# A macaron layer block of eight experts: the last batch's routing runs three tiles earlier from a buffer of its own, and TensorE transposes the identity 26 and 20 times in two idle stretches

## The chip, the cores and the metric

The kernel runs on one core of a Trainium2 chip. The metric is the device time of one execution in microseconds; before the change its median over three runs is 846.33 us (846.28 to 849.0). TensorE, VectorE, ScalarE, GpSimd and SyncE are called by these names or, as in the profile, PE, DVE, ACT, POOL and SP.

## What is computed

```python
x = x + 0.5 * ffn(layernorm(x))     # 4096 tokens of 128 numbers
x = x + attention(layernorm(x))     # 8 sequences of 512, 16 heads of 8
x = x + 0.5 * ffn(layernorm(x))

def ffn(x):                          # 8 experts, the best 2 for each token
    scores = x @ Wr + br
    _, topk_idx = jax.lax.top_k(scores, 2)
    weights = softmax over the two chosen scores
    for i in range(8):
        h = relu(xi @ W1[i] + b1[i])         # 128 -> 512
        out += (h @ W2[i] + b2[i]) * weights[..., i]
```

All of it is float32.

## The kernel before

Every token is computed for its two experts only. Tokens of one expert are gathered into tiles of 128 rows; there are `NT` = 71 tiles in each of the two feed-forward layers.

**Front.** Four chunks of x are normalized (by ScalarE, then by VectorE). TensorE's `front` turns four blocks of 128 tokens at a time (L1171), multiplies them by the router's weights (L1176) and turns the scores back (L1182). VectorE picks the two experts of each token and works out the slots; 32 steps of comparisons on POOL, DVE and ACT and small matmuls (L1193) then build the slot map, and one matmul (L1198) hands out each tile's expert number. TensorE next waits for `experts_known` and for the first gathered rows (`xs_in`).

**First layer's tiles.** POOL gathers the rows of each tile (L724). PE turns a tile (L1204), multiplies by the first weights (L1213), and after ACT and DVE have applied relu to two of four parts each, by the second weights (L1224). In iteration n PE does `turn(n + 2)`, `up(n + 1)`, `down(n)`.

**Attention.** Eight sequences; while sequence b is in attention, POOL and the others do the second layer's normalization, router and row placement for the sequence before it. For each of the eight batches of 512 tokens POOL sends the normalized rows to their experts' regions in `x_slots` with 8 indirect DMAs (`send`, L668). The rows lie in the buffer `xr`, which all batches share, and `sent` counts the DMAs that landed.

**Second layer's tiles.** Again 71 iterations (`turn2`, `up2`, `down2` on PE; `fetch2`, which copies an expert's weights of the first matmul, and `hidden2` on ACT; `turned2`, `hidden2`, `result2` on DVE). SP loads the rows (L835); POOL scatters each tile's result to `y_rows` (L773), one indirect DMA a tile. `ys2` has `DEEP` = 7 places, so `result2(n)` waits for the scatter of tile n - 7. Tiles 0 to 40 (`EARLY_TILES` = 41) hold whole tiles of the first six batches, and can run before the last two batches are placed. The last two batches are finished between these tiles, by code that is written by iteration number on each engine. For batch `NB - 2` that is `places` and one `send` in each of POOL's iterations 2 to 9. For batch `NB - 1` it is, in this order: attention's output (PE n = 5, DVE n = 6), the moments (DVE n = 7, 8), the power -1/2 (POOL m = 8), `shift2` (DVE n = 13), `normalize_last` (ACT n = 13 and 15, four ACTIVATEs each, into `xr`), `turn_n` and `route` (PE n = 16, 17), the top two (DVE n = 18 to 21), `choose` (POOL m = 22), `rank_of` (PE n = 25), `places` (POOL m = 26), eight `send`s (POOL m = 27 to 34) and the lists of the late tiles (DVE n = 29 to 36).

Two waits of this stage matter here:

```python
if j == 0:
    act.wait_ge(shifted_ready, BY_ACT * 4 // CT + 3)
    act.wait_ge(sent, 16 * TOPK * BT * (NB - 1))
...
if n in (0, EARLY_TILES):
    sp.wait_ge(lists, 1 if n == 0 else 2)
    sp.wait_ge(sent, 16 * TOPK * BT * (EARLY_BATCHES if n == 0 else NB))
```

The first is in ACT's `normalize_last`: it may not overwrite `xr` before all sends of batch `NB - 2` have landed. The second is in SP's `load_tiles`: tile 41 is loaded when all sends of all batches have landed. Each engine works in order, so what stands behind a wait on its engine is held too.

Of the kernel before, what the change touches and what calls it, by code (L numbers as in the profile page):

```python
# [29 lines left out]
P = 128  # L30
# [26 lines left out]
BY_ACT = 2  # L57
HOTS = 4
# [39 lines left out]
def build(nc, x_in, wr_in, br_in, experts, wqkv_in, wo_in, bqk_in, bvo_in, out):  # L98
    with ExitStack() as ctx:
# [178 lines left out]
        w_up2 = xn[:].rearrange("p t d -> p (t d)")[:, 0:AHEAD * W2_AT].rearrange("p (a n) -> p a n", a=AHEAD)  # L278
        xsT2 = sb("xsT2", [P, 2, P])
# [216 lines left out]
        def _(pool):  # L496
# [166 lines left out]
            def send(b, pairs=range(TOPK * BT)):  # L663

                wait_alone(pool, filled, 16 * BT * (b + 1), pool_waited)
                for i in pairs:
                    j, t = i // BT, i % BT
                    nc.gpsimd.indirect_dma_start(  # L668
                        x_slots, bass.IndirectOffsetOnAxis(ap=dest[:, j, t:t + 1], axis=0),
                        xr[:, j, t, :], None).then_inc(sent, 16)  # L670

            def name_rows(b):

                pool.wait_ge(sent, 16 * TOPK * BT * b)
                nc.gpsimd.tensor_copy(xr[:, :, :, D:D + 1].rearrange("p j t o -> p j (t o)"),
                                      ids[:, :, BT * b:BT * b + BT]).then_inc(xr_ready, 1)
# [75 lines left out]
            for m in range(NT):  # L752
                if m == 2:
                    places(NB - 2)
                if 2 <= m < 10:
                    send(NB - 2, (m - 2,))
                if m == 8:
                    pool.wait_ge(var2_ready, NB)
                    nc.gpsimd.tensor_tensor(rstd2[:], var_eps2[:], neg_half[:, 0:BT], ALU.pow).then_inc(rstd2_ready, 1)
                if m == 12:  # L760
                    name_rows(NB - 1)
                if m == 22:
                    choose(NB - 1)
                if m == 26:
                    places(NB - 1)
                if m == 27:
                    pool.wait_ge(xr_first, NB)
                    pool.wait_ge(xr_ready, 2 * NB)
                if 27 <= m < 35:
                    send(NB - 1, (m - 27,))  # L770

                pool.wait_ge(y_sb, done(NT + m))
                nc.gpsimd.indirect_dma_start(  # L773
                    y_rows, bass.IndirectOffsetOnAxis(ap=row_to[:, m:m + 1], axis=0),
                    ys2[:, m % DEEP, :], None).then_inc(y_out[m % DEEP], 16)
# [147 lines left out]
        def _(act):  # L923
# [73 lines left out]
            def normalize_last(j):  # L997

                if j == 0:
                    act.wait_ge(shifted_ready, BY_ACT * 4 // CT + 3)  # L1000
                    act.wait_ge(sent, 16 * TOPK * BT * (NB - 1))
                for t in range(BT):
                    last = nc.scalar.activation(xr[:, j, t, 0:D], x[:, BT * (NB - 1) + t, :], ACT.Identity,
                                                bias=shift2[:, t:t + 1], scale=rstd2[:, t:t + 1])
                last.then_inc(xr_ready if j else xr_first, 1)
# [132 lines left out]
            for n in range(NT):  # L1138
                if n == 1:
                    rank_out(NB - 2)  # L1140
                elif n == 4:
                    turn_attn_out(NB - 1)
                elif n == 13:
                    normalize_last(0)
                elif n == 15:
                    normalize_last(1)
                elif n == 17:
                    nT_out(NB - 1)
                elif n == 26:
                    rank_out(NB - 1)  # L1150
                elif n == 38:
                    act.wait_ge(gap2_ready, 1)
                    nc.scalar.activation(gap2[:], gap2[:], ACT.Exp).then_inc(gap2_exp, 1)
                if n + 2 < NT:
                    fetch2(n + 2)
                if n + 1 < NT:
                    hidden2(n + 1)

        @block.tensor
        def _(pe):  # L1160
# [4 lines left out]
            def front():  # L1165
# [32 lines left out]
                nc.tensor.matmul(ps_expert, expert_at[:], ident[:], start=True, stop=True).then_inc(expert_ps, 1)  # L1198

# [60 lines left out]
            def turn_n(b):  # L1260
                pe.wait_ge(xr_first, b + 1)
                for j in range(BT):
                    mm = nc.tensor.transpose(ps_spare[:, j * P:(j + 1) * P], xr[:, 0, j, 0:D], ident[:])
                mm.then_inc(nT_ps, 1)
# [181 lines left out]
            pe.wait_ge(consts, 1)  # L1446
            pe.wait_ge(router_in, 32)
            front()
            pe.wait_ge(experts_known, 1)
# [45 lines left out]
            for n in range(NT):  # L1495
# [11 lines left out]
                elif n == 16:  # L1507
                    pe.wait_ge(o_sb, NB)
                    turn_n(NB - 1)
                elif n == 17:  # L1510
                    route(NB - 1)
                elif n == 25:
                    pe.wait_ge(route_sb, NB)
                    rank_of(NB - 1)
# [7 lines left out]
        def _(dve):  # L1522
# [495 lines left out]
            for n in range(NT):  # L2018
# [8 lines left out]
                elif n == 13:  # L2027
                    dve.wait_ge(rstd2_ready, NB)
                    nc.vector.scalar_tensor_tensor(shift2[:], meanvar2[:, :, 0], -1.0, rstd2[:], ALU.mult, ALU.mult).then_inc(shifted_ready, 1)
                elif 18 <= n < 22:  # L2030
                    for m in range(3 * (n - 18), 3 * (n - 18) + 3):
                        top2(NB - 1, m)
                elif 29 <= n < 29 + LATE_STEPS:
                    late_lists(n - 29)
# [43 lines left out]
```

## Time and profile before

| | |
|---|---|
| median of 3 runs | 846.33 us |
| profiled execution, whole time | 846.98 us |
| its span, first to last instruction | 845.2 us |
| mean granted TensorE clock | 0.961 |
| PE busy | 770.2 us, 91% |
| DVE, ACT, POOL busy | 75%, 64%, 50% |

The whole time of the profiled execution is 1.8 us more than its span, and 0.65 us more than the median. The granted clock is a share of 2.4 GHz, so 0.50 is 1.2 GHz. Stages by the trace's clock: front and slot map to about 67 us, first layer's tiles 73 to about 235 us, attention to 677 us, second layer's tiles 677 to 830 us, then the last results are added and stored.

### The profile page before, as it was taken

To read this page: it belongs to the slowest core of one execution; us is meant where nothing else is said; L and a number is where in the kernel's file an instruction comes from. 1 tells how busy PE (TensorE), PEld (TensorE's weight loads), DVE (VectorE), ACT (ScalarE), POOL (GpSimd) and SP (SyncE) were. 2 spreads that over 40 slices of the span, in tenths; PEclk is the share of its full clock that TensorE was granted. 3 is DMA by queue.
4 is the path that set the end of the run, shared out by engine and by line. 5 is a ranking of instruction groups with operands and counts; after the bars stand their busy time and mean duration, and the time that the engine had idled before them with its cause. 6 is when DMAs were issued, how large, how long until landed. Compare 5 with 4: busy or idle time off the path is not lost.

```text
span 845.2 us, 19678 instructions
## 1 busy us (share of the span) xinstructions
PE 770.2 (91%) x5042; PEld 535.2 (63%) x5042; DVE 637.1 (75%) x1911; ACT 543.6 (64%) x1181; POOL 421.5 (50%) x568
## 2 busy tenths in 40 slices
PE   3546999999999999999999999999999897998993
PEld 1215998999854555555555555555555387997993
DVE  6784565687688788888898897888888354684687
ACT  3274777666566766766666667767666766675771
POOL 5086667744074524663754743530513347575542
PEclk9856999999999999999999999999999998999997
DMA  8991435622165262463542733624531312222274
GB/s 330 285 226 51 120 83 174 160 62 56 50 198 135 76 206 77 148 170 81 183 132 83 214 100 94 197 56 154 138 109 50 93 49 75 68 83 74 75 235 154
DMA packets 104859, 107.89 MB, mean 128 GB/s; under 512 B 9890, under 2 KB 85026, under 8 KB 102658
## 3 DMA queue, kind: packets, MB, share of 16 engines
q1 hardware_dynamic: 96130, 88.59, 35.9%
q0 software_dynamic: 8640, 18.24, 7.6%
q8 instruction: 42, 0.69, 0.4%
q14 instruction: 47, 0.39, 0.2%
HBM read 42.29 MB, written 53.94 MB: 114 GB/s over the span
## 4 chain that ended last, share of the span: by engine, by line
PE 81%; DVE 8%; issue 4%; ACT 3%; POOL 2%; DMA 2%; DVEq 0%; ACTq 0%; SPq 0%; POOLq 0%
PE psum L1339 15%; PE psum L1351 14%; PE psum L1330 14%; PE psum L1213 8%; PE psum L1224 7%; PE psum L1242 7%; PE psum L1255 6%; PE psum L1287 2%; DVE neg_max L1882 1%; ACT tile_row L1100 1%; PE psum L1176 1%; PE psum L1204 1%; PE psum L1291 1%; PE psum L1304 1%; PE psum L1233 1%
## 5 line engine op out<-in xcount | busy, mean ns | idle before, releaser
L1882 DVE TENSOR_REDUCE neg_max<-psum 128x1 f32<-128x512 f32 x512 | 331.4, 684 | 49.8 <-PE psum L1330 48.9
L1048 ACT ACTIVATE xn<-psum 128x512 f32<-128x512 f32 x512 | 276.1, 596 | 119.5 <-PE psum L1339 117.2
L1339 PE MATMUL psum<-qx,kx 128*128 128x512 f32 x512 | 227.0, 448 | 1.4 <-ACT xn L1048 0.9
L1330 PE MATMUL psum<-kx,qx 128*128 128x512 f32 x512 | 206.9, 404 | 2.8 <-DVE neg_max L1882 1.9
L1339 PEld LDWEIGHTS psum<-qx,kx 128*128 128x128 f32 x512 | 95.6, 188 | 131.0 <-ACT xn L1048 108.5
L1351 PE MATMUL psum<-xn,vx 128*32 128x512 f32 x1024 | 136.4, 605 | 0.7 <-ACT xn L1048 0.7
L1330 PEld LDWEIGHTS psum<-kx,qx 128*128 128x128 f32 x512 | 96.7, 189 | 26.2 <-DVE neg_max L1882 12.4
L773 POOL DMA_INDIRECT y_rows<-ys,row_to x71 | 69.7, 982 | 62.8 <-DVE ys L1798 53.2
L724 POOL DMA_INDIRECT xs<-xn_rows,token x71 | 67.8, 955 | 36.3 <-PE psum L1204 17.8
L1242 PE MATMUL psum<-xsT,xn 128*128 128x128 f32 x568 | 78.0, 282 | 4.9 <-issue 4.3
L1224 PE MATMUL psum<-w_all,hT 128*128 x568 | 77.2, 279 | 1.1 <-issue 1.1
L1213 PE MATMUL psum<-xsT,w_up 128*128 128x128 f32 x568 | 77.0, 280 | 0.2 <-issue 0.2
L1255 PE MATMUL psum<-w_all,hT 128*128 x568 | 77.1, 280 | 0.1
L1242 PEld LDWEIGHTS psum<-xsT,xn 128*128 128x128 f32 x568 | 71.4, 197 | 5.5 <-issue 4.5
L668 POOL DMA_INDIRECT x_slots<-xr,dest x64 | 62.3, 974 | 24.2 <-issue 20.5
L988 ACT ACTIVATE hT<-psum,xn 128x128 f32<-128x128 f32 x142 | 44.4, 364 | 45.7 <-PE psum L1242 43.5
L566 POOL DMA_INDIRECT rows<-y_slots,slot_now x64 | 61.3, 958 | 23.8 <-issue 17.3
L1224 PEld LDWEIGHTS psum<-w_all,hT 128*128 128x128 f32 x568 | 70.0, 193 | 4.6 <-issue 2.6
L1213 PEld LDWEIGHTS psum<-xsT,w_up 128*128 128x128 f32 x568 | 70.7, 196 | 1.1 <-issue 1.0
L1255 PEld LDWEIGHTS psum<-w_all,hT 128*128 128x128 f32 x568 | 70.7, 195 | 0.3 <-issue 0.2
L958 ACT ACTIVATE hT<-psum,w_up 128x128 f32<-128x128 f32 x142 | 44.3, 363 | 40.2 <-PE psum L1213 40.1
L1749 DVE TENSOR_SCALAR hT<-psum,w_up 128x128 f32<-128x128 f32 x142 | 43.3, 346 | 34.3 <-PE psum L1213 33.9
(240 smaller groups left out, 941.3 us busy)
## 6 DMA issues: line engine op xcount, KB each, us to landing
x_slots<-unfilled SPq DMA_DIRECT2D x32, 576.0 KB
qk_rows<-q_parts SPq DMA_DIRECT2D x16, 512.0 KB
qk_rows<-k_parts SPq DMA_DIRECT2D x16, 512.0 KB
qx<-qk_rows SPq DMA_DIRECT2D x32, 256.0 KB
kx<-qk_rows SPq DMA_DIRECT2D x32, 256.0 KB
rows<-x_slots SPq DMA_DIRECT2D x71, 72.0 KB
w_all<-in_experts SPq DMA_DIRECT2D x8, 578.0 KB, 11.4
y_slots<-ys SPq DMA_DIRECT2D x71, 64.0 KB
```

Of the source, the lines that this page charges most:

```text
L668: nc.gpsimd.indirect_dma_start(x_slots, bass.IndirectOffsetOnAxis(ap=dest[:, j, t:t + 1], axis=0), xr[:, j, t, :], None).then_inc(sent, 16)
L724: nc.gpsimd.indirect_dma_start(xs[:, t % XS_DEEP, :], None, xn_rows, bass.IndirectOffsetOnAxis(ap=token[:, t:t + 1], axis=0)).then_inc(xs_ ...
L773: nc.gpsimd.indirect_dma_start(y_rows, bass.IndirectOffsetOnAxis(ap=row_to[:, m:m + 1], axis=0), ys2[:, m % DEEP, :], None).then_inc(y_out ...
L1048: nc.scalar.activation(probs[:, c % 2, j, :], ps_st[place], ACT.Exp, scale=HD ** -0.5).then_inc(exp_sb, 1)
L1213: mm = nc.tensor.matmul(ps_h[b][c], w_up[:, n % AHEAD, c * P:(c + 1) * P], xsT[:, b, :], start=True, stop=True)
L1224: mm = nc.tensor.matmul(ps_y[b], hT[:, b, c, :], w_all[:, one(e), W2_AT + c * D:W2_AT + (c + 1) * D].rearrange("p e n -> p (e n)"), start= ...
L1242: mm = nc.tensor.matmul(ps_h[b][c], w_up2[:, n % AHEAD, c * P:(c + 1) * P], xsT2[:, b, :], start=True, stop=True)
L1255: mm = nc.tensor.matmul(ps_y[b], hT2[:, b, c, :], w_all[:, one(e), W2_AT + c * D:W2_AT + (c + 1) * D].rearrange("p e n -> p (e n)"), start ...
L1330: nc.tensor.matmul(bank, qx[:, g, j, c * P:(c + 1) * P], kx[:, g, j, :], start=True, stop=True).then_inc(s_ps, 1)
L1339: nc.tensor.matmul(ps_st[place], kx[:, g, j, c * P:(c + 1) * P], qx[:, g, j, :], start=True, stop=True).then_inc(st_ps, 1)
L1351: mm = nc.tensor.matmul(ps_acc[32 * j:32 * j + 32, :], vx[:, c, J * g + j, :], probs[:, c % 2, j, :], start=(c == 0 and g % SHARE == 0), s ...
L1882: nc.vector.tensor_reduce(neg_max[:, g % 2, j, c:c + 1], bank, AX.X, ALU.max, negate=True).then_inc(s_max, 1)
```

## The change

Four things are changed.

1. A view `xr_last` of the end of `xn` (1152 of its 4096 numbers in a partition) holds the last batch's rows in place of `xr`. `xn` held the exponentials of attention and now also holds `w_up2` in its first 2576 numbers; the two don't overlap. The waits for `sent` in `normalize_last` and in `name_rows` are gone.
2. All steps of batch `NB - 1` from the power -1/2 on are written three iterations earlier.
3. `normalize_last` works in four pieces of two ACTIVATEs, in ACT's iterations 11, 12, 16 and 17; the first two give `xr_first`.
4. `keep_clock` transposes the identity, 26 times ahead of the router's first wait and 20 times between the slot map's last matmul and the first tile, into `ps_xsT`, where nobody reads it before it is written again.

```diff
+WARM = (26, 20)
...
+        xr_last = xn[:].rearrange("p t d -> p (t d)")[:, TT * D - TOPK * BT * ROW:TT * D].rearrange("p (j t n) -> p j t n", j=TOPK, t=BT)
...
+                part = xr_last if isinstance(b, int) and b == NB - 1 else xr
                 for i in pairs:
                     j, t = i // BT, i % BT
                     nc.gpsimd.indirect_dma_start(
                         x_slots, bass.IndirectOffsetOnAxis(ap=dest[:, j, t:t + 1], axis=0),
-                        xr[:, j, t, :], None).then_inc(sent, 16)
+                        part[:, j, t, :], None).then_inc(sent, 16)
 
             def name_rows(b):
 
-                pool.wait_ge(sent, 16 * TOPK * BT * b)
-                nc.gpsimd.tensor_copy(xr[:, :, :, D:D + 1].rearrange("p j t o -> p j (t o)"),
+                nc.gpsimd.tensor_copy(xr_last[:, :, :, D:D + 1].rearrange("p j t o -> p j (t o)"),
                                       ids[:, :, BT * b:BT * b + BT]).then_inc(xr_ready, 1)
...
-                if m == 8:
+                if m == 5:
                     pool.wait_ge(var2_ready, NB)
...
-                if m == 22:
+                if m == 19:
                     choose(NB - 1)
-                if m == 26:
+                if m == 23:
                     places(NB - 1)
-                if m == 27:
+                if m == 24:
                     pool.wait_ge(xr_first, NB)
                     pool.wait_ge(xr_ready, 2 * NB)
-                if 27 <= m < 35:
-                    send(NB - 1, (m - 27,))
+                if 24 <= m < 32:
+                    send(NB - 1, (m - 24,))
...
-            def normalize_last(j):
-
-                if j == 0:
+            def normalize_last(i):
+
+                j = i // 2
+                if i == 0:
                     act.wait_ge(shifted_ready, BY_ACT * 4 // CT + 3)
-                    act.wait_ge(sent, 16 * TOPK * BT * (NB - 1))
-                for t in range(BT):
-                    last = nc.scalar.activation(xr[:, j, t, 0:D], x[:, BT * (NB - 1) + t, :], ACT.Identity,
+                for t in range(2 * (i % 2), 2 * (i % 2) + 2):
+                    last = nc.scalar.activation(xr_last[:, j, t, 0:D], x[:, BT * (NB - 1) + t, :], ACT.Identity,
                                                 bias=shift2[:, t:t + 1], scale=rstd2[:, t:t + 1])
-                last.then_inc(xr_ready if j else xr_first, 1)
+                if i % 2:
+                    last.then_inc(xr_ready if j else xr_first, 1)
...
-                elif n == 13:
-                    normalize_last(0)
-                elif n == 15:
-                    normalize_last(1)
-                elif n == 17:
+                elif 11 <= n < 13:
+                    normalize_last(n - 11)
+                elif 16 <= n < 18:
+                    normalize_last(n - 14)
+                elif n == 14:
                     nT_out(NB - 1)
...
+            def keep_clock(times):
+
+                for _ in range(times):
+                    nc.tensor.transpose(ps_xsT, ident[:], ident[:])
+
...
             pe.wait_ge(consts, 1)
+            keep_clock(WARM[0])
             pe.wait_ge(router_in, 32)
             front()
+            keep_clock(WARM[1])
             pe.wait_ge(experts_known, 1)
...
-                elif n == 16:
+                elif n == 13:
                     pe.wait_ge(o_sb, NB)
                     turn_n(NB - 1)
-                elif n == 17:
+                elif n == 14:
                     route(NB - 1)
-                elif n == 25:
+                elif n == 22:
                     pe.wait_ge(route_sb, NB)
                     rank_of(NB - 1)
...
-                elif n == 13:
+                elif n == 10:
                     dve.wait_ge(rstd2_ready, NB)
...
-                elif 18 <= n < 22:
-                    for m in range(3 * (n - 18), 3 * (n - 18) + 3):
+                elif 15 <= n < 19:
+                    for m in range(3 * (n - 15), 3 * (n - 15) + 3):
                         top2(NB - 1, m)
-                elif 29 <= n < 29 + LATE_STEPS:
-                    late_lists(n - 29)
+                elif 26 <= n < 26 + LATE_STEPS:
+                    late_lists(n - 26)
```

On ScalarE, in the second layer's tiles, this stands in a row before, from the copy of tile 14's weights on (`xn<-w_all` is `fetch2`, `hT<-psum,xn` is `hidden2`):

```order
L979 ACTIVATE xn<-w_all 128x644
L988 ACTIVATE hT<-psum,xn 128x128 [waits y_ps,w_up_sb,h_ps]
L988 ACTIVATE hT<-psum,xn 128x128
L1003 ACTIVATE xr<-x,shift,rstd 128x128 [waits sent,shifted_ready]
L1003 ACTIVATE xr<-x,shift,rstd 128x128 x3
L975 TENSOR_LOAD expert
L975 ISA x2
L979 ISA [waits y_sb]
```

And this in the changed kernel, from the copy of tile 12's weights on:

```order
L981 ACTIVATE xn<-w_all 128x644
L990 ACTIVATE hT<-psum,xn 128x128 [waits y_ps,w_up_sb,h_ps]
L990 ACTIVATE hT<-psum,xn 128x128
L1005 ACTIVATE xn<-x,shift,rstd 128x128 [waits shifted_ready]
L1005 ACTIVATE xn<-x,shift,rstd 128x128
L977 TENSOR_LOAD expert
L977 ISA x2
L981 ISA [waits y_sb]
L981 ACTIVATE xn<-w_all 128x644
L990 ACTIVATE hT<-psum,xn 128x128 [waits y_ps,w_up_sb,h_ps]
L990 ACTIVATE hT<-psum,xn 128x128
L1005 ACTIVATE xn<-x,shift,rstd 128x128 x2
```

The wait for `sent` is gone, the normalization stands two tiles earlier, and it is split over two tiles.

On GpSimd, before, the last batch's `choose` and the row of scatters ahead of its sends (`y_rows<-ys` is the scatter of one tile's result):

```order
L773 DMA y_rows<-ys,row_to 17408x128 [waits y_sb] x3
L675 COPY xr<-ids 128x8 [waits sent]
L773 DMA y_rows<-ys,row_to 17408x128 [waits y_sb] x10
L635 COPY before_b<-before_b 128x8 [waits top_step,rank_ps]
L636 TENSOR_TENSOR chosen<-choice 128x32
L640 TENSOR_TENSOR before_b<-before_b,chosen 128x8 [waits before_first,chosen_ready]
L640 TENSOR_TENSOR before_b<-before_b,chosen 128x8 [waits chosen_ready] x3
L773 DMA y_rows<-ys,row_to 17408x128 [waits y_sb] x4
L655 TENSOR_TENSOR place<-rank,region 128x32 [waits rank_sb]
```

And the same place in the changed kernel:

```order
L775 DMA y_rows<-ys,row_to 17408x128 [waits y_sb] x3
L677 COPY xn<-ids 128x8
L775 DMA y_rows<-ys,row_to 17408x128 [waits y_sb] x7
L637 COPY before_b<-before_b 128x8 [waits top_step,rank_ps]
L638 TENSOR_TENSOR chosen<-choice 128x32
L642 TENSOR_TENSOR before_b<-before_b,chosen 128x8 [waits before_first,chosen_ready]
L642 TENSOR_TENSOR before_b<-before_b,chosen 128x8 [waits chosen_ready] x3
L775 DMA y_rows<-ys,row_to 17408x128 [waits y_sb] x4
L657 TENSOR_TENSOR place<-rank,region 128x32 [waits rank_sb]
```

Seven scatters instead of ten stand between `name_rows` and `choose`; the four behind `choose` stay.

On TensorE the changed kernel begins like this:

```order
L1206 MATMUL psum<-ident 128x128 [waits consts]
L1206 MATMUL psum<-ident 128x128 x25
L1174 MATMUL psum<-ident,xn 128x128 [waits xnT_sb,xn_ready,router_in]
L1174 MATMUL psum<-ident,xn 128x128 x3
L1174 MATMUL psum<-ident,xn 128x128 [waits xnT_sb,xn_ready]
```

The first two rows are new, ahead of the router's first transposes. The other 20 stand directly behind the one matmul that reads `expert_at` and ahead of the first tile's transpose.

## Rows read from the trace of the kernel before

**Rows 1.** The page: the chain that ended last, share of the span by engine.

```profile
PE 81%; DVE 8%; issue 4%; ACT 3%; POOL 2%; DMA 2%; DVEq 0%; ACTq 0%; SPq 0%; POOLq 0%
```

**Rows 2.** Timeline of ACT around 708 us: start, duration, what, [idle before, releaser].

```profile
705.61 0.63 ACT L988 ACTIVATE hT<-psum,xn 128x128 f32<-128x128 f32 x2 [0.52 <-PE psum L1242]
710.36 1.65 ACT L1003 ACTIVATE xr<-x,shift,rstd 128x128 f32<-128x128 f32 x4 [4.12 <-DMA x_slots<-xr,dest]
```

**Rows 3.** Timeline of PE: turns of tiles 15, 16, 19, 40, 41, 42, `down2(13)`, `turn_n`.

```profile
706.30 0.27 PE L1233 MATMUL psum<-ident,rows 128*128 128x128 f32 x1
...
707.30 1.06 PE L1255 MATMUL psum<-w_all,hT 128*128 x8
708.20 0.27 PE L1233 MATMUL psum<-ident,rows 128*128 128x128 f32 x1
...
718.89 0.60 PE L1263 MATMUL psum<-ident,xr 128*128 128x128 f32 x4
...
722.61 0.31 PE L1233 MATMUL psum<-ident,rows 128*128 128x128 f32 x1
...
763.02 0.27 PE L1233 MATMUL psum<-ident,rows 128*128 128x128 f32 x1
...
769.06 0.47 PE L1233 MATMUL psum<-ident,rows 128*128 128x128 f32 x1 [3.98 <-DMA rows<-x_slots]
...
772.61 0.27 PE L1233 MATMUL psum<-ident,rows 128*128 128x128 f32 x1
```

**Rows 4.** Timeline of DVE: the last batch's variance.

```profile
697.67 0.17 DVE L1842 TENSOR_SCALAR var_eps<-meanvar 128x4 f32<-128x4 f32 x1
```

**Rows 5.** Timeline of POOL: a send; scatters of tiles 13, 21, 22, 25, 26; the last send.

```profile
696.80 0.96 POOL L668 DMA_INDIRECT x_slots<-xr,dest  x1 [0.30 <-issue]
...
714.41 0.95 POOL L773 DMA_INDIRECT y_rows<-ys,row_to  x1 [0.30 <-issue]
...
732.89 0.96 POOL L773 DMA_INDIRECT y_rows<-ys,row_to  x1 [0.94 <-DVE ys L1798]
...
736.24 1.00 POOL L773 DMA_INDIRECT y_rows<-ys,row_to  x1 [0.45 <-issue]
...
740.57 0.96 POOL L773 DMA_INDIRECT y_rows<-ys,row_to  x1 [0.79 <-DVE ys L1798]
...
744.68 1.02 POOL L773 DMA_INDIRECT y_rows<-ys,row_to  x1 [0.79 <-DVE ys L1798]
...
763.98 0.97 POOL L668 DMA_INDIRECT x_slots<-xr,dest  x1 [0.30 <-issue]
```

**Rows 6.** Timeline of the first 20 us: POOL's last constant, PE's first work.

```profile
6.74 0.13 POOL L532 IOTA partition<- 128x1 f32 x1
...
13.86 1.09 PE L1171 MATMUL psum<-ident,xn 128*128 128x128 f32 x4 [13.86 <-ACT xn L929]
```

**Rows 7.** Chain that ended last, the router's first rounds: start, duration, what.

```profile
15.20 1.12 PE psum L1171 x4
16.32 1.81 PE psum L1176 x2
18.12 0.59 PE psum L1171 x4
18.71 0.95 PE psum L1176 x2
```

**Rows 8.** Timeline of PE between the slot map and the third tile.

```profile
66.93 0.58 PE L1198 MATMUL psum<-ident,expert_at 128*1 128x128 f32 x2
...
73.02 0.45 PE L1204 MATMUL psum<-ident,xs 128*128 128x128 f32 x1 [5.50 <-DMA xs<-xn_rows,token]
...
74.17 0.47 PE L1204 MATMUL psum<-ident,xs 128*128 128x128 f32 x1 [0.71 <-DMA xs<-xn_rows,token]
...
79.78 1.06 PE L1213 MATMUL psum<-xsT,w_up 128*128 128x128 f32 x8
```

**Rows 9.** Windows: stretch, length, busy time of each engine, granted clock, DMA.

```profile
79.00:80.00 1.00, 1.00 (x8) 1.00 (x8) 0.13 (x1) 0.75 (x2) 0.92 (x1) 0.77 0.27 66
...
710.00:711.00 1.00, 0.00 (x0) 0.00 (x0) 0.00 (x0) 0.64 (x2) 0.69 (x2) 0.97 0.51 131
```

More of the change, by code:

```diff
@@ L1142, in _ @@
                     turn_attn_out(NB - 1)
-                elif n == 13:
-                    normalize_last(0)
-                elif n == 15:
-                    normalize_last(1)
-                elif n == 17:
+                elif 11 <= n < 13:
[3 more added lines that the diff above has]
+                elif n == 14:
                     nT_out(NB - 1)
-                elif n == 26:
+                elif n == 23:
                     rank_out(NB - 1)
@@ L1261, in turn_n @@
                 pe.wait_ge(xr_first, b + 1)
+                part = xr_last if isinstance(b, int) and b == NB - 1 else xr
                 for j in range(BT):
-                    mm = nc.tensor.transpose(ps_spare[:, j * P:(j + 1) * P], xr[:, 0, j, 0:D], ident[:])
+                    mm = nc.tensor.transpose(ps_spare[:, j * P:(j + 1) * P], part[:, 0, j, 0:D], ident[:])
                 mm.then_inc(nT_ps, 1)
```

## The prediction

> **What bounds the kernel now.** I read the page first, for the engine on the chain that ended last: PE holds 81% of it [rows 1]. So what is gained must be time in which PE stood still, or worked at half its clock, while the chain went through something else. I then went through the chain in order of time in the two places that the diff touches, and through each engine's timeline there. In the second layer's tiles PE stops twice. In the front it works at half rate twice.
>
> *The first stop.* ACT waits 4.12 us for a DMA into `x_slots` before its four ACTIVATEs of `normalize_last` [rows 2]. These stand ahead of the copy of tile 15's weights, so PE starts turn 16 at 708.20 and gets to turn 19 only at 722.61 [rows 3]: 14.4 us for three tiles.
>
> *The second stop.* Turn 40 is at 763.02; turn 41 waits 3.98 us for its rows, which SP loads when the last send has landed, and stands at 769.06 [rows 3]. Turn 42 follows at 772.61, 3.55 us later instead of 1.90 (turn 15 to turn 16).
>
> *The front.* The router's first round takes 1.12 and 1.81 us for what takes 0.59 and 0.95 us afterwards [rows 7]. These durations are those of 1.2 GHz, and then of 2.4 GHz. From turn 1 at 74.17 to tile 2's up at 79.78 PE does two ups, a down and two turns in 5.6 us [rows 8]; the granted clock comes up inside the window from 79 to 80 us, at a mean of 0.77, so at about 79.5 [rows 9].
>
> **Part 1, the first stop.** Without the wait for `sent`, ACT's normalization waits for `shift2` alone. I follow that chain. POOL's scatter of tile 5 and the send ahead of it are issued without a gap from what stands before them, and the power now comes between them, in iteration 5, behind send 3, which ends at 696.80 + 0.96 = 697.76 [rows 5]. The variance is ready at 697.67 + 0.17 = 697.84 [rows 4]. So POOL hardly waits there. ACT's iteration 11 begins two tiles ahead of the end of `hidden2(13)` (below), at 706.24 - 2 x 1.90 = 702.4. That leaves 4.6 us for the power and for `shift2`, two small operations. No wait is left on this path.
>
> ACT now does two ACTIVATEs in each of two tiles, 1.65 / 2 = 0.83 us each time [rows 2]. It has 0.52 us to spare in a tile [rows 2], so it runs 0.31 us late after one and 0.62 us after both. Who waits for that: `hidden2(13)` ends at 705.61 + 0.63 = 706.24, and the down that reads it starts at 707.30 [rows 2, 3]. The 1.06 us between them cover 0.62. I cost the split at nothing; if that cover were gone, it would cost 0.6 us twice.
>
> What stays is `turn_n` and `route` with the copy it waits for: from `turn_n` to turn 19 PE takes 722.61 - 718.89 = 3.72 us, 1.82 more than a tile [rows 3]. In the changed kernel both stand at tiles 15 and 16. Turn 19 comes at 708.20 + 3 x 1.90 + 1.82 = 715.7 instead of 722.61. **Gain 6.9 us.** This holds the half clock behind the stop too.
>
> **Part 2, the second stop.** PE wants turn 41 at 763.02 + 1.90 - 6.9 = 758.0. When is it loaded? This is POOL's chain, which the first stop hid. POOL is behind PE here, as each of eight iterations holds a send and a scatter, so I add up its own work from the scatter of tile 13 at 714.41 [rows 5]. This one doesn't move, as POOL was working through its queue up to it.
>
> - Five scatters more at 1.27 us (0.97 and a gap of 0.30): tile 18 at 720.8.
> - `choose` between tiles 21 and 22 took 736.24 - 732.89 = 3.35 us with one scatter [rows 5]: tile 19 at 724.1.
> - Three scatters: tile 22 at 727.9.
> - `places` between tiles 25 and 26 took 744.68 - 740.57 = 4.11 us [rows 5]: tile 23 at 732.0.
> - Eight sends with their scatters: 763.98 - 744.68 = 19.30 us [rows 5] to the last send, which so starts at 751.3.
> - From its start to turn 41: 769.06 - 763.98 = 5.08 us [rows 3, 5], landing and SP's load: 756.4.
>
> Rows for turn 41 are there 1.6 us before PE wants them. PE reaches tile 41 6.9 us earlier; POOL's last send is 12.7 us earlier. **Gain 769.06 - 758.0 - 6.9 = 4.1 us, and 3.55 - 1.90 = 1.65 us of half clock behind it, together 5.8 us.** `result2(38)` needs the scatter of tile 31, which starts 1.3 us behind the last send, at 752.6; if its landing takes no more than the 5.08 us that a send needs with the load behind it, it is there by 757.7, before 758. `rank_of` needs the end of `choose`, at about 720.8 + 3.35 = 724.1 at the latest, in PE's iteration 22, at 715.7 + 5 x 1.90 = 725.2. All that follows to the end moves along.
>
> **Part 3, 26 transposes.** The trace has no run of transposes without other work. Their price at 1.2 GHz is bounded by 0.22 us in a stream (1.12 us for four [rows 7], less 0.23 of run-out) and by 0.47 us for one alone [rows 8]. They write one place but depend on nothing, as the four of the router's round; I take 0.22. From 6.87, when POOL's last constant is written, they take 5.7 us, to 12.6, and less if the clock comes up on the way. PE's first work is at 13.86 [rows 6], so nothing is held up. At 0.47 they would end at 19.1 and hold the router 5.2 us.
>
> Does the clock hold? It rose after 5.3 us of work at 74.17 to 79.5 [rows 8, 9], and by 18.12 after 2.9 us from 15.20 [rows 7]. It fell 2.5 us after PE's last work: turn 16 ended at 708.20 + 0.27 = 708.47, and the window from 710 to 711 has a mean of 0.97, so about 710.94 [rows 3, 9]. Between the last transpose and 13.86 lie 1.3 to 3 us, and then one short group. At full clock the round that starts at 15.20 ends at 15.20 + 0.59 + 0.95 = 16.7 instead of 18.12 [rows 7], with the same rhythm behind: 1.4 us. If the clock falls again ahead of 15.20, the gain is 0. Between these ends I take half, **0.7 us**, as the gap's upper end is past the 2.5 us.
>
> **Part 4, 20 transposes.** L1198 ends at 67.5 [rows 8]. 20 x 0.22 = 4.4 us end at 71.9, before turn 0 at 73.02 [rows 8]. At full clock: turn 1 still at 74.17 (its rows set it), tile 0's up (0.90, 708.20 - 707.30 [rows 3]) to 75.2, relu 0.63 [rows 2], turn 2 when its rows land, like turn 1 some 1.2 us behind the one before, at 75.4, tile 1's up to 76.4, tile 0's down to 77.3, tile 2's up at 77.45 instead of 79.78: 2.3 us. The gap to turn 0 is 1.1 to 2 us, shorter than the 2.5 us. Ends 0 and 2.3; I take **2.3 us**. PE is the chain from there to attention, so it carries.
>
> **The sum.** 846.98 us (profiled execution, whole) - 6.9 - 5.8 - 0.7 - 2.3 = 831.3 us. The median of the runs is 0.65 us lower than the profiled one; I leave that inside the range.
>
> **The rivals.**
>
> *A: the transposes don't raise the clock.* Then parts 3 and 4 give nothing: 846.98 - 12.7 = 834.3. For it: no stretch here shows transposes alone doing it. Against it: up to 18.12 only 1.8 us of PE's work had been matmuls (from 16.32), with 1.1 us of transposes in front [rows 7], and the clock came up, sooner than anywhere else. The Trainium skill ("TensorE: Matmul & The Clock Gate", Part 4: PE-mode transpose) says that transpose-mode work doesn't count as busy for the clock in the same way; by that rule it is 834.3 us, and the router's first round speaks, weakly, against the rule.
>
> *B: the clock comes up and falls again before the work starts, in both places.* Same time, 834.3, for another reason; the windows would show 1.00 for a stretch ahead of turn 0.
>
> *C: a wait remains at tile 41.* If POOL is 1.6 us or more behind my sum, PE waits for the excess; with a stop over 2.5 us the clock falls too and costs 1.65. A stop of 2.5 us gives 831.3 + 2.5 + 1.65 = 835.5. For it: the cover is small and the chain long. Against: its terms are measured rows.
>
> *D: slower.* The transposes may not stream. With a price p each, the first 26 have 13.86 - 6.87 = 7.0 us and the 20 have 5.5 us [rows 6, 8]. Beyond it they push the router and the first tile. 46p - 12.5 is equal to part 1 and 2's 12.7 at p = 0.55 us; at 0.6 us the time is 849.4. The highest price in the trace is 0.47 us for one alone [rows 8], and that would give 843.4.
>
> **How the numbers follow.** The stops go and at least one place keeps its clock: 0.60, of it most at 830 to 833. A and B together 0.27, at 834.3. C 0.10, 832 to 837. D and anything as slow 0.03. Likeliest is 831.3. The range holds the sum with both clock gains whole and the median's offset (829.9, down to 829) and on the upper side A, B and most of C, to 836.5. About 0.3% (2.5 us) is what a measurement can tell from no change here. All but D and its like are faster by more than that: faster 0.97, same 0.01, slower 0.02.
>
> **What would show it.** Right: no wait of ACT before L1005; PE's windows full from 690 on and clock 1.00 until 826; turn 19 of the second layer 6.9 us sooner against turn 16; no idle time, or under 1 us, before turn 41; `x_slots` sends without gaps; granted clock 1.00 at turn 0, and the first L1174 group at 0.6 us. Wrong: idle time with a DMA into `x_slots` or `y_rows` as releaser; L1206 above 0.25 us each; the clock at 0.50 at 75 us.

## The result, and the profile after

| | before | after |
|---|---|---|
| median | 847.16 us (4 runs, 846.28 to 849.0) | 834.18 us (4 runs, 832.12 to 836.1) |
| profiled execution, whole | 846.98 us | 832.12 us |
| its span | 845.2 us | 830.4 us |
| mean granted clock | 0.961 | 0.968 |
| PE busy | 770.2 us, 91% | 773.2 us, 93% |

The ratio is 0.9844, 95% interval 0.981 to 0.9877: 13.0 us faster. The time lies inside the range, 2.9 us above the point. The profiled execution is the fastest of the four, so its trace shows the change at its best.

The page, the chain that ended last by engine (answers to [rows 1]):

```profile
PE 84%; DVE 7%; ACT 3%; issue 3%; DMA 1%; POOL 1%; DVEq 0%; ACTq 0%; POOLq 0%
```

**The two stops.** The windows of the second layer's tiles (stretch, length, busy time of PE, weight loads, DVE, ACT, POOL, clock, DMA):

```profile
700.00:710.00 10.00, 9.69 (x87) 9.50 (x86) 5.19 (x23) 7.45 (x19) 7.56 (x9) 1.00 0.31 93
...
750.00:760.00 10.00, 10.00 (x90) 9.79 (x89) 6.81 (x31) 7.39 (x18) 7.56 (x9) 1.00 0.31 93
```

PE's timeline gives the turns of tiles 16, 19 and 41, with `turn_n` (L1272) and `route` (L1278); answers to [rows 3]:

```profile
704.03 0.60 PE L1272 MATMUL psum<-ident,xn 128*128 128x128 f32 x4
...
706.84 1.06 PE L1278 MATMUL psum<-wr,nT 128*128 128x8 f32 x8 [0.31 <-ACT nT L997]
707.75 0.31 PE L1241 MATMUL psum<-ident,rows 128*128 128x128 f32 x1
...
713.48 0.27 PE L1241 MATMUL psum<-ident,rows 128*128 128x128 f32 x1
...
755.76 0.27 PE L1241 MATMUL psum<-ident,rows 128*128 128x128 f32 x1
```

From 690 to 810 PE stands for 0.31 us, ahead of `route`, at a granted clock of 1.00. Turn 0 of this layer moved too (676.82 to 674.55; 1.88 of these 2.27 us are there by tile 2's up of the first layer), so I count from it. Turn 19 stands 713.48 - 674.55 = 38.93 us behind it, before 722.61 - 676.82 = 45.79: 6.86 us less. Turn 41: 81.21 and 92.24, 11.03 us less. Turn 44 (761.77 and 776.71), past the half clock of the second stop: 12.67 us less.

ACT (answers to [rows 2]) has no wait ahead of the normalization L1005, and no DMA as releaser:

```profile
700.07 0.87 ACT L1005 ACTIVATE xn<-x,shift,rstd 128x128 f32<-128x128 f32 x2
...
701.96 0.88 ACT L1005 ACTIVATE xn<-x,shift,rstd 128x128 f32<-128x128 f32 x2
```

POOL (answers to [rows 4, 5]): the power, which DVE's variance releases, the scatters of tiles 13, 19 and 23, the last send:

```profile
695.66 1.05 POOL L761 TENSOR_TENSOR rstd<-var_eps,neg_half 128x4 f32<-128x4 f32 x1 [0.17 <-DVE var_eps L1853]
...
712.23 0.95 POOL L775 DMA_INDIRECT y_rows<-ys,row_to  x1 [0.30 <-DVE ys L1809]
...
721.87 1.00 POOL L775 DMA_INDIRECT y_rows<-ys,row_to  x1 [0.45 <-DVE ys L1809]
...
729.84 1.02 POOL L775 DMA_INDIRECT y_rows<-ys,row_to  x1 [0.79 <-DVE ys L1809]
...
749.12 0.96 POOL L671 DMA_INDIRECT x_slots<-xn,dest  x1 [0.30 <-issue]
```

The last send starts at 749.12. With the 5.08 us that it took before until turn 41, the rows are there at 754.2, and PE wants them at 755.76: a cover of 1.56 us.

**The front and the first tiles.** PE's timeline, with the 26 and the 20 transposes (L1206), the router's turns (L1174), the tiles' turns (L1212), ups (L1221) and down (L1232); answers to [rows 6, 8]:

```profile
6.92 5.81 PE L1206 MATMUL psum<-ident 128*128 128x128 f32 x26 [6.92 <-POOL partition L534]
13.71 0.63 PE L1174 MATMUL psum<-ident,xn 128*128 128x128 f32 x4 [0.98 <-issue]
15.20 0.66 PE L1174 MATMUL psum<-ident,xn 128*128 128x128 f32 x4 [0.86 <-ACT xn L931]
...
65.67 0.58 PE L1201 MATMUL psum<-ident,expert_at 128*1 128x128 f32 x2
66.18 4.53 PE L1206 MATMUL psum<-ident 128*128 128x128 f32 x20
71.78 0.31 PE L1212 MATMUL psum<-ident,xs 128*128 128x128 f32 x1 [1.07 <-DMA xs<-xn_rows,token]
72.83 0.33 PE L1212 MATMUL psum<-ident,xs 128*128 128x128 f32 x1 [0.74 <-DMA xs<-xn_rows,token]
73.03 1.13 PE L1221 MATMUL psum<-xsT,w_up 128*128 128x128 f32 x8
...
74.30 1.90 PE L1221 MATMUL psum<-xsT,w_up 128*128 128x128 f32 x8
75.99 1.92 PE L1232 MATMUL psum<-w_all,hT 128*128 x8
...
77.90 1.06 PE L1221 MATMUL psum<-xsT,w_up 128*128 128x128 f32 x8
```

The chain of the router's second round (answers to [rows 7]) and the clock (answers to [rows 9]):

```profile
15.86 0.95 PE psum L1179 x2
16.81 0.59 PE psum L1174 x4
```

```profile
70.00:71.00 1.00, 0.71 (x4) 0.31 (x2) 0.00 (x0) 0.44 (x1) 0.69 (x2) 0.50 0.20 66
71.00:72.00 1.00, 0.22 (x1) 0.14 (x1) 0.00 (x0) 0.00 (x0) 0.70 (x2) 0.98 0.02 4
...
74.00:75.00 1.00, 1.00 (x7) 0.87 (x6) 0.80 (x3) 0.62 (x2) 0.92 (x1) 0.73 0.21 66
75.00:76.00 1.00, 1.00 (x7) 1.00 (x7) 0.01 (x1) 0.74 (x1) 0.69 (x2) 0.50 0.26 74
```

In this execution the front held 2.4 GHz: the round at 15.20 is over at 16.81 instead of 18.12, and L1201 stands at 65.67 instead of 66.93, 1.26 us sooner. Ahead of the first tile the clock came up at about 71.0, behind 4.5 us that held transposes and nothing else; in the kernel before it reads 0.50 there until 79. It was there for the first up (1.13 us for eight), fell at about 74.5, and came back ahead of 77.90. The second up and the first down ran at 1.2 GHz. From L1201 to tile 2's up it is 12.23 us, before 12.85.

So parts 1 and 2 are in the trace as forecast. The clock is kept in the front, and ahead of the first tile only as far as the first up. What the transposes are worth on average, one trace can't tell.

### The profile page after: what moved, and what is told of

It is laid out like the page before. It is cut to its first block, busy times and chain, and to the rows that moved or that the text cites. A ratio compares the mean times of both kernels' runs of the same rounds, so it can differ in the third digit from the quotient of the medians.

```text
span 830.4 us, 19768 instructions
## 1 busy us (share of the span) xinstructions
PE 773.2 (93%) x5088; PEld 539.1 (65%) x5088; DVE 637.1 (77%) x1911; ACT 542.9 (65%) x1181; POOL 421.2 (51%) x568
## 4 chain that ended last, share of the span: by engine, by line
PE 84%; DVE 7%; ACT 3%; issue 3%; DMA 1%; POOL 1%; DVEq 0%; ACTq 0%; POOLq 0%
PE psum L1348 16%; PE psum L1360 14%; PE psum L1339 14%; PE psum L1221 8%; PE psum L1250 8%; PE psum L1232 7%; PE psum L1263 7%; PE psum L1296 2%; DVE neg_max L1893 2%; ACT tile_row L1103 1%; PE psum L1212 1%; ACT tile_row L1101 1%; PE psum L1241 1%; PE psum L1179 1%; PE psum L1300 1%
## 5 line engine op out<-in xcount | busy, mean ns | idle before, releaser
L1232 PE MATMUL psum<-w_all,hT 128*128 x568 | 77.5, 280 | 1.0 <-issue 1.0
L1221 PE MATMUL psum<-xsT,w_up 128*128 128x128 f32 x568 | 76.1, 277 | 0.1
L1250 PE MATMUL psum<-xsT,xn 128*128 128x128 f32 x568 | 75.5, 276 | 0.6 <-ACT xn L981 0.6
L1232 PEld LDWEIGHTS psum<-w_all,hT 128*128 128x128 f32 x568 | 70.1, 193 | 4.5 <-issue 2.4
L1221 PEld LDWEIGHTS psum<-xsT,w_up 128*128 128x128 f32 x568 | 69.7, 193 | 1.1 <-issue 0.9
L1250 PEld LDWEIGHTS psum<-xsT,xn 128*128 128x128 f32 x568 | 69.1, 192 | 1.1 <-DVE xsT L1792 0.8
L671 POOL DMA_INDIRECT x_slots<-xr,dest x56 | 54.5, 973 | 21.7 <-issue 18.0
```

Source lines behind the costliest of these rows:

```text
L1221: mm = nc.tensor.matmul(ps_h[b][c], w_up[:, n % AHEAD, c * P:(c + 1) * P], xsT[:, b, :], start=True, stop=True)
L1232: mm = nc.tensor.matmul(ps_y[b], hT[:, b, c, :], w_all[:, one(e), W2_AT + c * D:W2_AT + (c + 1) * D].rearrange("p e n -> p (e n)"), start= ...
L1250: mm = nc.tensor.matmul(ps_h[b][c], w_up2[:, n % AHEAD, c * P:(c + 1) * P], xsT2[:, b, :], start=True, stop=True)
```

## The experiments

*My theory:* the two stops are 12.7 us. The transposes do raise the clock, but it falls again in the idle time behind them, so as placed they give next to nothing. *Rivals:* they don't raise it and the gain seen is chance; or they are worth 2 to 3 us and the stops less than 12.7; or the half clock behind the stop comes from the split and the order, not from the stop. Kernels of one group share a chip and the runs of the kernel before; each was profiled in one execution. In the edits below `WARM` counts the transposes ahead of the router and ahead of the first tile.

### First chip: which transposes count (before: 847.64 us, 11 runs)

The changed kernel again, and with each place alone or none:

```diff
-WARM = (26, 20)
+WARM = (0, 0)     # and (26, 0), (0, 20)
```

> The changed kernel again, on the chip of the three below and with their runs of the kernel before, as its runs so far lie between 832.1 and 836.1 us. Theory S (the stops carry the gain: 12.7 us from the last batch's earlier steps and buffer, 1.3 from the 26 transposes, 0.6 from the 20, by the trace of the changed kernel): 13 to 15 us under the kernel before. Theory C (the clock carries more than the trace of one execution shows): the same number, it is the split among the next three that differs.

> Changed kernel with 0 and 0 transposes. Theory S: 12.7 us under the kernel before, about 834.3 for a before of 847; the router's first round is back at 1.1 and 1.8 us and turn 0 of the first layer near 73.0. Theory C: less than 11 us under the kernel before, the difference to the changed kernel over 3.5 us. A third theory, that the transposes cost what they bring: same time as the changed kernel within 0.5 us.

> Changed kernel with 26 and 0 transposes. Theory S: 1.3 us under the kernel with none, all of it up to the router's end (the slot map's last matmul ends 1.3 us sooner than before). Theory C: 1.4 us or more and more behind it. If the clock falls again ahead of 15.2 us in some executions, the median gain is under 1 us and the spread wide.

> Changed kernel with 0 and 20 transposes. Theory S: 0.6 us under the kernel with none, as the clock comes up and falls again while only turns 0 and 1 run (1.00 at 72 to 74 us, 0.50 at 75 to 77). Theory C, and my forecast: 2.3 us, the clock at 1.00 from turn 0 on. By chance of when the clock changes it may lie anywhere from 0 to 2.3 us in one execution.

| transposes | median | ratio, interval | profiled: L1201 | L1201 to tile 2's up |
|---|---|---|---|---|
| 26, 20 | 835.18 us | 0.985 [0.9837, 0.9863] | 67.27 | 11.82 |
| none | 835.08 us | 0.9852 [0.9839, 0.9865] | 66.86 | 12.74 |
| 26, 0 | 834.34 us | 0.9844 [0.9831, 0.9857] | 68.14 | 11.85 |
| 0, 20 | 836.1 us | 0.9865 [0.9851, 0.988] | 67.43 | 13.15 |

Without any transpose the change gives 847.64 - 835.08 = 12.6 us, the sum of parts 1 and 2. With both it gives 12.5, so the third theory's number holds too: placed like this, the transposes bring no more than they cost. All four intervals overlap. In all eleven traces of kernels that have the buffer and the move, turn 44 of the second layer stands 87.2 to 87.5 us behind turn 0, in the kernel before 99.89. Of the two places apart, the 26 come out 0.7 and 0.9 us faster ((0, 0) to (26, 0); (0, 20) to (26, 20)), the 20 come out 1.0 and 0.8 us slower, none of it clear of the intervals. The 1.3 us that I expected of the 26 alone and the 0.6 of the 20 alone did not come.

Why, the traces show. In the kernel with (26, 0) PE's timeline and windows read:

```profile
6.92 4.68 PE L1206 MATMUL psum<-ident 128*128 128x128 f32 x26 [6.92 <-POOL partition L534]
13.71 1.09 PE L1174 MATMUL psum<-ident,xn 128*128 128x128 f32 x4 [2.10 <-issue]
15.21 1.11 PE L1174 MATMUL psum<-ident,xn 128*128 128x128 f32 x4 [0.41 <-ACT xn L931]
```

```profile
12.00:14.00 2.00, 0.29 (x2) 0.32 (x3) 1.97 (x15) 2.00 (x6) 1.58 (x1) 0.93 1.02 419
...
20.00:22.00 2.00, 2.00 (x11) 0.84 (x10) 2.00 (x9) 0.80 (x2) 0.77 (x1) 0.86 1.04 377
```

26 transposes took 4.68 us here, less than the 26 x 0.22 = 5.7 of 1.2 GHz, so the clock came up on the way. They end early, PE stands 2.10 us, and at about 13.7 the clock is gone. It is back at about 20.6, while the kernel before had it by 18.12. L1201 stands at 68.14, later than the 66.86 and 67.43 of the kernels without front transposes in this group. In (26, 20) the clock fell at about 16.3, in the middle of the router's second round:

```profile
15.20 0.66 PE L1174 MATMUL psum<-ident,xn 128*128 128x128 f32 x4 [0.86 <-ACT xn L931]
15.78 1.45 PE L1179 MATMUL psum<-rows,wr 128*8 128x512 f32 x2
```

The two kernels of the next group that also have 26 in front give 68.45 and 68.22, with the clock gone at 14.5 and 14.0. So five profiled executions have the 26: L1201 stands at 65.67 to 68.45, 67.55 on average. The seven without front transposes, the kernel before among them, have 66.59 to 67.94, 67.16 on average. A front whose filler ends too early is worse off than one without: the three that lost the clock by 14.5 lie above all seven.

In (0, 20) PE stands 2.13 us between the last transpose and turn 0. The clock came up at about 70.3 and was gone at 73.7, ahead of the first up:

```profile
67.94 3.54 PE L1206 MATMUL psum<-ident 128*128 128x128 f32 x20
73.62 0.35 PE L1212 MATMUL psum<-ident,xs 128*128 128x128 f32 x1 [2.13 <-DMA xs<-xn_rows,token]
...
74.97 1.99 PE L1221 MATMUL psum<-xsT,w_up 128*128 128x128 f32 x8
```

In (26, 20) it was gone at 74.3, also ahead of the first up. From L1201 to tile 2's up the three executions with 20 take 12.23, 11.82 and 13.15 us, 12.40 on average; the seven without transposes there 11.76 to 13.04, 12.54 on average.

### Second chip: the buffer alone, the earlier steps alone, and more transposes ahead of the tile (before: 847.45 us, 17 runs)

Before with the buffer alone (the steps stay in their old iterations, four ACTIVATEs at a time, no transposes), and the changed kernel with the shared buffer and both its waits back, no transposes:

Buffer only, against before, and shift only, against the changed kernel:

```diff
-                        xr[:, j, t, :], None).then_inc(sent, 16)
+                        part[:, j, t, :], None).then_inc(sent, 16)
...
-                pool.wait_ge(sent, 16 * TOPK * BT * b)
...
-                    act.wait_ge(sent, 16 * TOPK * BT * (NB - 1))
```

```diff
-WARM = (26, 20)
+WARM = (0, 0)
...
-                part = xr_last if isinstance(b, int) and b == NB - 1 else xr
+                part = xr
...
+                pool.wait_ge(sent, 16 * TOPK * BT * b)
...
+                    act.wait_ge(sent, 16 * TOPK * BT * (NB - 1))
```

> Kernel before with the last batch's rows in a buffer of their own and the two waits for the earlier sends gone; all steps stay at their old iterations, no transposes. Theory S: the first stop goes (6.9 us), the second becomes a stop of about 3.7 us as the last send starts near 756.6 and turn 41 is wanted at 758.0 but loaded at 761.7; with the clock falling behind it 1.65 more. So 7 to 9 us under the kernel before. Rival B1 (the buffer alone does it, moving the steps adds nothing): 12 us or more. Rival B2 (the buffer adds nothing without the move): under 2 us.

> Changed kernel without the buffer: the last batch's rows in the shared buffer, both waits back, steps three iterations earlier, no transposes. Theory S: ACT stops at iteration 11 from about 702.5 to 710.4, so the first stop is some 3 us longer; the second stop is gone (5.8 us). 2 to 4 us under the kernel before. Rival B1: no gain or slower. Rival B2 (the move alone does it): 10 us or more.

**Buffer only:** 842.5 us, 0.9946 [0.9932, 0.996], 5.0 us faster; from turn 0 to turn 44 5.8 us less. I had expected 7 to 9. PE's rows show a small stop where the four ACTIVATEs stand, and the second stop, which stays whole with its half clock:

```profile
708.76 1.13 PE L1242 MATMUL psum<-xsT,xn 128*128 128x128 f32 x8 [0.81 <-DVE xsT L1782]
```

```profile
762.84 0.33 PE L1233 MATMUL psum<-ident,rows 128*128 128x128 f32 x1 [3.92 <-DMA rows<-x_slots]
...
764.01 1.79 PE L1255 MATMUL psum<-w_all,hT 128*128 x8
```

```profile
706.38 1.65 ACT L1003 ACTIVATE xn<-x,shift,rstd 128x128 f32<-128x128 f32 x4 [0.67 <-DVE shift L2030]
```

ACT first waits 0.67 us for `shift2`, which DVE computes in the same iteration, and then does all four ACTIVATEs, 1.65 us. The copy of the next weights (L980) ends at 708.66 behind them, and the up that reads it starts at 708.76. By turn 19 5.64 us are gained instead of 6.86, so the earlier steps and the split together are worth 1.2 us there; which of the two how much, no run separates. The half clock stands behind the stop here too, with the old order and undivided pieces, so it comes with the stop.

**Shift only:** 845.77 us, 0.9978 [0.9968, 0.9988], 1.7 us faster, where I had expected 2 to 4; turn 44 1.85 us sooner against turn 0. ACT's wait doubles, as ACT comes sooner and the sends land when they did:

```profile
709.20 0.88 ACT L1007 ACTIVATE xr<-x,shift,rstd 128x128 f32<-128x128 f32 x2 [8.01 <-DMA x_slots<-xr,dest]
```

```profile
710.80 2.05 PE L1252 MATMUL psum<-xsT,xn 128*128 128x128 f32 x8 [7.38 <-issue]
```

The second stop is gone: from turn 19 to turn 44 it is 5.54 us less. But 3.69 us more stand ahead of turn 19. Alone the buffer and the move give 5.0 and 1.7 us, together 12.6: neither removes PE's wait by itself, since each leaves one of the two places where the last batch's chain is late.

On the same chip, with 30 in place of 20, and with 28 and five more between turns 0 and 1:

```diff
-WARM = (26, 20)
+WARM = (26, 30)   # or (26, 28) and:
             turn(0)
+            for _ in range(5):
+                nc.tensor.transpose(ps_y[1], ident[:], ident[:])
             turn(1)
```

> Changed kernel with 26 and 30 transposes. At 0.22 us each all 30 end at about 72.8, where turn 1's rows land anyway; so it costs at most 0.3 us, and if idle time lets the clock fall again, 30 keep it longer than 20: theory G (the gap behind the transposes is what loses the clock) 0.5 to 1.5 us under the changed kernel in the median. Theory H (the clock falls because turns 0 and 1 alone are too little, whatever stands ahead): same as the changed kernel, with turn 0 up to 1 us later.

> Changed kernel with 26 and 28 transposes, and 5 more between turns 0 and 1 into a place of PSUM that nobody reads. Theory G: the idle time between turns 0 and 1 is filled too, clock 1.00 from turn 0 to tile 2, 1.5 us under the changed kernel (the 2.3 us of the forecast less the 0.6 had). Theory H: the same time as the kernel with 30. If the transposes are still at 1.2 GHz there, turn 1 comes up to 1 us late and it is 0 to 0.5 us slower.

30: 833.45 us, 0.9834 [0.9821, 0.9847]. 28 + 5: 833.71 us, 0.9837 [0.9824, 0.9849]. From L1201 to tile 2's up 10.85 and 10.83 us, against 12.54 on average without transposes there. The last of 30 ends 0.52 us before turn 0, and both ups run at 2.4 GHz:

```profile
68.96 5.22 PE L1206 MATMUL psum<-ident 128*128 128x128 f32 x30
74.70 0.30 PE L1212 MATMUL psum<-ident,xs 128*128 128x128 f32 x1 [0.52 <-DMA xs<-xn_rows,token]
...
75.86 1.13 PE L1221 MATMUL psum<-xsT,w_up 128*128 128x128 f32 x8
```

That is theory G's outcome and not H's. The five between the turns add nothing to it. But 30 both last longer than 20 and end nearer to the work; no run separates these two.

### Third chip: the idle time filled in both places (before: 847.3 us, 9 runs, of which one took 4184.6 us and is left out of the ratios)

44 ahead of the router's first turn and 7 behind it, which reach to the second; 30 + 5 ahead of the tiles; each place alone, and none once more:

```diff
-WARM = (26, 20)
+WARM = (44, 30)   # (44, 0); (0, 30); (0, 0)
...                      # with 44 only:
                         mm.then_inc(xnT_ps, 1)
+                        if q == 0:
+                            keep_clock(7)
...                      # with (44, 30) only:
             turn(0)
+            for _ in range(5):
+                nc.tensor.transpose(ps_y[1], ident[:], ident[:])
             turn(1)
```

> Changed kernel with 44 transposes ahead of the router, 7 more behind the first four turned blocks, 30 ahead of the first tile and 5 between turns 0 and 1. Theory G (transposes raise the clock as matmuls do, and it is the idle time left behind them that loses it again): no round of the router at 1.1 us, the slot map's last matmul 1.3 us sooner than in the kernel with none, and tile 2's up 10.8 us behind it; 3.0 to 3.5 us under the kernel with none. Theory H (in the front the clock falls whatever is done, by chance): the profile shows rounds at 1.1 us again, and the time is that of the kernel with 26 and 30, 1.6 us under none.

> Changed kernel with 44 and 7 transposes at the router and none ahead of the first tile. Theory G: 1.3 us under the kernel with none. Theory H: within 0.5 us of it, either way. If 44 are too many, the first four blocks start later than 14.3 us and the gain is less by what is over.

> Changed kernel with 0 and 30 transposes. Theory G: 2.0 us under the kernel with none, from 12.7 us between the slot map's last matmul and tile 2's up to 10.8. If it takes the 26 ahead of the router too to see this, less than 1 us.

> Changed kernel with no transposes, again, on the chip of the three above, so that they have it beside them: 12.7 us under the kernel before.

| transposes | median | ratio, interval | L1201 | to tile 2's up |
|---|---|---|---|---|
| none | 835.19 us | 0.9857 [0.9839, 0.9875] | 67.35 | 13.04 |
| 44 + 7, 0 | 833.94 us | 0.9844 [0.9825, 0.9862] | 65.68 | 12.89 |
| 0, 30 | 832.53 us | 0.983 [0.9814, 0.9845] | 67.00 | 10.88 |
| 44 + 7, 30 + 5 | 832.07 us | 0.9823 [0.9806, 0.9841] | 65.78 | 10.83 |

PE of the kernel with both:

```profile
14.19 0.60 PE L1174 MATMUL psum<-ident,xn 128*128 128x128 f32 x4
14.62 0.93 PE L1208 MATMUL psum<-ident 128*128 128x128 f32 x7
15.39 0.60 PE L1174 MATMUL psum<-ident,xn 128*128 128x128 f32 x4
...
66.30 5.24 PE L1208 MATMUL psum<-ident 128*128 128x128 f32 x30
71.93 0.30 PE L1214 MATMUL psum<-ident,xs 128*128 128x128 f32 x1 [0.39 <-DMA xs<-xn_rows,token]
72.07 0.71 PE L1466 MATMUL psum<-ident 128*128 128x128 f32 x5
...
73.30 1.13 PE L1223 MATMUL psum<-xsT,w_up 128*128 128x128 f32 x8
...
74.39 1.13 PE L1223 MATMUL psum<-xsT,w_up 128*128 128x128 f32 x8
```

No round and no up is at half rate, as theory G has it. Of the two places, the one ahead of the tiles is clear: with 30 every run lies under every run with none (832.07 to 832.78 against 833.7 to 835.92), 2.7 us by the medians. From L1201 to tile 2's up the four kernels with 30 or 28 take 10.83 to 10.88 us, 1.7 less than the 12.54 on average without, and 2.0 less than the kernel before.

The front is less clear. With 44 + 7 L1201 stands at 65.68 and 65.78, ahead of all seven kernels without front transposes. By the medians that is 1.25 us alone and 0.5 beside the 30, and in both comparisons the runs overlap. In the profiled executions part of the gain is lost again: from tile 20's turn to tile 40's in the first layer these two kernels take 44.36 and 44.68 us, the twelve others 43.15 to 43.88. Why is open. None gives 12.1 us here, where I had expected 12.7. The fastest kernel by the ratios is the one with both; it and the changed kernel of the first chip differ by 0.9823 against 0.985, on two chips, and their intervals overlap at the edge.

## Why the prediction came out as it did

- **Part 1, first stop, 6.9 us: right.** Turn 19 is 6.86 us nearer to turn 0. The sign that I named, 6.9 us "against turn 16", should have named turn 0: `turn_n` and `route` now stand ahead of turn 16, and against it turn 19 is 8.68 us sooner. POOL waits 0.17 us ahead of the power ("hardly waits"), ACT waits for nothing ahead of L1005, and two ACTIVATEs take 0.87 us where 0.83 was used. From `turn_n` to turn 16 it is 707.75 - 704.03 = 3.72 us, the figure that was used. The split at nothing is right: no idle time of PE comes of it.
- **Part 2, second stop, 5.8 us: right.** Measured 4.17 (11.03 - 6.86) and 1.64 (12.67 - 11.03), forecast 4.1 and 1.65. POOL's chain ran as added up: last send to turn 41's want with 1.56 us to spare, forecast 1.6. Rival C is excluded: no trace of a kernel with buffer and move has a stop at tile 41, though the margin is small. Buffer only shows what the stop costs where it stays: 3.92 us, and a down of 1.79.
- **The premise of both transposing parts, that the clock rises: right**, and rival A is excluded. The window from 71 to 72 us has 0.98 behind transposes alone; the 26 took 4.68 us in one kernel. The Trainium skill ("TensorE: Matmul & The Clock Gate", Part 4: PE-mode transpose) says that transpose-mode work doesn't count as busy for the clock in the same way. For these float32 transposes of the identity the runs show otherwise, and the measurement decides.
- **Part 3, 26 transposes, 0.7 us as half of 1.4: a wager, and its lower end was wrong.** One execution shows one end or the other. L1201 stands 1.26 us sooner than before in the profiled execution of the result; over the five profiled executions with 26 it stands 0.4 us later than without on average (67.55 and 67.16). By the medians it is 0.7 and 0.9 us faster, inside the noise. What I lacked: a lost clock is not a gain of 0. In (26, 0) it came back at 20.6 us, later than the 18.12 of the kernel before, so the lower end lies below 0. My "2.9 us from 15.20" for the rise in the kernel before also left out the four transposes at 13.86.
- **Part 4, 20 transposes, 2.3 us: the step that failed.** I wrote that the gap to turn 0 "is 1.1 to 2 us, shorter than the 2.5 us", and took the whole gain. The gap was 1.07 us and the clock was at 1.00 at turn 0, and it still fell at 74.5, behind two gaps (1.07 and 0.74 us) with one transpose between them. I had read how long the clock survives one idle stretch after full work, and used it for a short filler followed by two stretches with 0.3 us of work between. I also asked whether the clock holds only as far as turn 0, while the gain lies in the ups behind it. Measured: 0.6 us in the profiled execution of the result, 0.1 on average over the three with 20; by the medians 1.0 and 0.8 us slower, within the noise. With 30, which run up to 0.5 us before turn 0, the gain is there: 2.0 us against the kernel before by the traces, 2.7 against none by the medians. So the size was nearly right, and the 20 did not get it.
- **The sum.** 831.3 had 3.0 us of clock in it. Without them it is 834.3, where rivals A and B stood, and the median is 834.18. What happened is mostly rival B, which with A had 0.27; the likeliest case, one place at least keeping its clock, had 0.60. The time lies in the range because the range reached up to the rivals' figure. B's form was right in two of three executions with 20, where the clock was gone ahead of the first up; in the profiled execution of the result it fell in the second up.
- **Rival D:** a transpose costs 4.53 / 20 = 0.23 us at 1.2 GHz, where 0.22 was used, so 20 and 26 end before the work is due. Even 44 and 7 hold the router's first turn up by 0.33 us (14.19 against 13.86) and its second by 0.19 (15.39 against 15.20). Excluded.

The executions of the changed kernel differ by 4 us (832.12 to 836.1). The two places of the clock explain part of that at most: the kernel before, without any transposes, also ranges over 2.5 to 3.3 us on each chip. The two profiled executions of the changed kernel differ by 2.3 us, 1.2 of it by tile 2's up (77.90 and 79.09). Where the rest comes from is open.

## What to carry to other kernels

Where a chain is late in two places, as by a shared buffer and a late start here, one cure alone leaves the other wait or makes it longer: 5.0 and 1.7 us alone, 12.6 together. Let a filler that is to keep the clock reach up to the work, as the 30 did and the 20 did not: count its own end at the full clock, since it speeds itself up, and follow the clock past the first short instruction to where work is unbroken. Where the clock can be kept or lost, one trace shows one outcome; price such a term by timed runs with and without it.

## What was not expected of the hardware

- Transposes of a float32 identity, with no other work, brought the granted clock from 0.50 to 1.00 (about 4.8 us from 66.18 to 71.0). The same 26 in the front took 5.81 us in two executions, at the rate of 1.2 GHz to their end, and 4.68, 4.80 and 5.07 in three others, so the clock came up at different times behind one and the same start.
- The clock also fell while PE was busy: at 74.5, after 1.6 us without a gap, with 0.31 us of work in the 2.1 us ahead of that. PE's rows alone do not say when it falls: behind 5.81 us of transposes and two gaps of 0.97 and 0.86 us it fell at 16.3 in one execution, and behind 5.81 us and gaps of 0.98 and 0.86 it held in the other.
- The granted clock in the windows reads 1.00 in the front of the kernel with (0, 20), from 12 to 20 us, while its groups of four take 1.08 and 1.11 us, the duration of 1.2 GHz. The kernel before and the kernels with none show the same. In the front the durations tell, not the column.
